# Attention outputs leave PSUM once a head: one 128x512 copy and one 256 KB transfer in place of four 128x128 copies and four 64 KB transfers

### Which function is being tuned?

```python
q = _fq_sym(q, axis=-1)                      # 16 heads of 16 columns, 2048 queries
k = _fq_sym(k, axis=-1)                      # 2048 keys
v = _fq_sym(v, axis=2)
attn = jnp.einsum('bhqd,bhkd->bhqk', q, k)
attn = jax.nn.softmax(attn.astype(jnp.float32), axis=-1)
attn = _fq_unsigned(attn, axis=-1)           # counts of 0 to 255
out = jnp.einsum('bhqk,bhkd->bhqd', attn, v)
out = jnp.transpose(out, (0, 2, 1, 3)).reshape(B, N, C)
return out @ Wp + bp
```

### What does the change do?

A bank of `psO` now holds a whole head: 16 tiles, four groups of 128 columns side by side. VectorE copies the bank once a head, 23 steps after the head's first tile began; SyncE's queue stores it with one transfer, 26 steps after. `saved` has two slots of 512 columns in place of four of 128. The last two heads keep their way, with their own function.

```diff
@@ -997,13 +997,14 @@
     RING = 4
     GROUP = 4
     HELD = 4
-    SAVED = 4
+    SAVED = 2
     LOAD_AT, WIDEN_AT, SCALE_AT = 8, 6, 12
     LOADS = 6
     FETCH_AT, LATE_FETCH_AT = 13, 17
     QUADS = P // GROUP
-    MOVE_LAG = 16
+    MOVE_LAG = 26
     SAVE_AT, SAVE_LAG = 3, 11
+    HEAD_SAVE_AT, HEAD_SAVE_LAG = 7, 23
     sq = sb("c_sq", [P, 2, TILES, 2])
     scores = sb("c_scores", [P, 2, TOKENS])
     counts = sb("c_counts", [P, RING, TOKENS], I16)
@@ -1012,10 +1013,11 @@
     row = sb("c_row", [P, RING, 3])
     sums = sb("c_sums", [P, 2, PER_PAIR])
     all_sums = sb("c_all_sums", [P, PAIRS, PER_PAIR])
-    saved = sb("c_saved", [P, SAVED, P])
+    saved = sb("c_saved", [P, SAVED, BLK])
     inverse = sb("c_inverse", [P, CH, TILES, HEADS // CH, HD])
     oT = sb("c_oT", [P, 2, CH, P])
-    DIRECT = (HEADS - 2) * TILES // GROUP
+    INDIRECT = HEADS - 2
+    DIRECT = INDIRECT * TILES
     sc = ctx.enter_context(ExitStack())
     psS = sc.enter_context(nc.psum_tensor("c_psS", [P, 2, HALFW], F32))
     psP = sc.enter_context(nc.psum_tensor("c_psP", [P, 2, BLK // P, P], F32))
@@ -1068,15 +1070,17 @@
 
             def weigh(b, j):
                 n, pair, q, place, u, i = at(b, j)
-                bank = j // GROUP % 2
-                if j % GROUP == 0 and (not isinstance(n, int) or n >= 2 * GROUP):
-                    pe.wait_ge(s["o_saved"], b * (PER_BODY // GROUP) + j // GROUP - 1)
+                direct = isinstance(n, int) and n >= DIRECT
+                bank = j // (GROUP if direct else TILES) % 2
+                if direct and j % GROUP == 0:
+                    pe.wait_ge(s["o_saved"], INDIRECT - 1 + (n - DIRECT) // GROUP)
+                elif j % TILES == 0 and (not isinstance(n, int) or n >= 2 * TILES):
+                    pe.wait_ge(s["o_saved"], b * (PER_BODY // TILES) + j // TILES - 1)
                 pe.wait_ge(s["p_back"], n + 1)
                 if place == 0:
                     pe.wait_ge(s["v_loaded"], pair + 1)
-                direct = isinstance(n, int) and n >= DIRECT * GROUP
                 rows = slice(P - QUADS, P) if direct else slice(QUADS * (j % GROUP), QUADS * (j % GROUP + 1))
-                t0 = j % GROUP * P if direct else 0
+                t0 = (j % GROUP if direct else j % TILES // GROUP) * P
                 pe.wait_ge(s[f"d_tr{j % RING}"], (b * (PER_BODY // RING) + j // RING + 1) * 16)
                 for c in range(TILES):
                     turned = countsT[:, j % RING, c // 2, :, c % 2] if c < 2 * PAIRED else countsD[:, j % RING, c - 2 * PAIRED, :]
@@ -1167,14 +1171,14 @@
 
         @block.sync
         def _(sp):
-            def move(m):
-                sp.wait_ge(s["o_saved"], m + 1)
-                sp.dma_start(out_d[m * GROUP:(m + 1) * GROUP].rearrange("a d t -> (a d) t"), saved[:, m % SAVED, :]).then_inc(s[f"o_moved{m % SAVED}"], 16)
+            def move(h):
+                sp.wait_ge(s["o_saved"], h + 1)
+                sp.dma_start(out_d[h * TILES:(h + 1) * TILES].rearrange("(g a) d t -> (a d) g t", a=GROUP),
+                             saved[:, h % SAVED, :].rearrange("p (g t) -> p g t", t=P)).then_inc(s[f"o_moved{h % SAVED}"], 16)
 
             def fetch(h):
                 r0 = h % (HEADS // CH) * HD
-                for slot in range(SAVED):
-                    sp.wait_ge(s[f"o_moved{slot}"], (h + 1) * 16)
+                sp.wait_ge(s[f"o_moved{h % SAVED}"], (h // SAVED + 1) * 16)
                 sp.dma_start(headsT[r0:r0 + HD, h // (HEADS // CH), :].rearrange("p (i t) -> p i t", i=TILES),
                              out_d[h * TILES:(h + 1) * TILES].rearrange("i d t -> d i t")[0:HD]).then_inc(s["o_back_in"], 16)
 
@@ -1190,8 +1194,8 @@
                 load_queries(sp, 0, r, slice(TOKENS // 2, TOKENS), "q_late")
             for n in range(HEADS * TILES):
                 pair, place = n // PER_PAIR, n % PER_PAIR
-                if n % GROUP == 0 and MOVE_LAG <= n < MOVE_LAG + DIRECT * GROUP:
-                    move((n - MOVE_LAG) // GROUP)
+                if (n - MOVE_LAG) % TILES == 0 and MOVE_LAG <= n < MOVE_LAG + DIRECT:
+                    move((n - MOVE_LAG) // TILES)
                 if place == FETCH_AT and pair >= 2:
                     fetch(2 * pair - 4)
                     fetch(2 * pair - 3)
@@ -1257,25 +1261,28 @@
                     take(b, j, 1)
                     if place == 2 and (not first or j > PER_PAIR):
                         keep_sums(b, j - place - 1)
-                    if j % GROUP == SAVE_AT and (not first or j >= SAVE_LAG):
-                        save(b, j - SAVE_LAG)
-
-            def save(b, j):
-
-                m = b * (PER_BODY // GROUP) + j // GROUP
-                dve.wait_ge(s["pv_done"], m * GROUP + GROUP)
-                if isinstance(m, int) and m >= DIRECT:
-                    t0 = m % (TILES // GROUP) * BLK
-                    target = headsT[P - QUADS:P, CH - 1, t0:t0 + BLK]
-                    if m < DIRECT + TILES // GROUP:
-                        nc.vector.tensor_copy(target, psO[P - QUADS:P, j // GROUP % 2, :]).then_inc(s["o_saved"], 1)
-                    else:
-                        dve.wait_ge(s["o_saved"], m)
-                        nc.vector.tensor_tensor(target, psO[P - QUADS:P, j // GROUP % 2, :], target, ALU.add).then_inc(s["o_saved"], 1)
-                    return
-                if not isinstance(m, int) or m >= SAVED:
-                    dve.wait_ge(s[f"o_moved{j // GROUP % SAVED}"], (b * (PER_BODY // GROUP // SAVED) + j // GROUP // SAVED) * 16)
-                nc.vector.tensor_copy(saved[:, j // GROUP % SAVED, :], psO[:, j // GROUP % 2, 0:P]).then_inc(s["o_saved"], 1)
+                    if j % TILES == HEAD_SAVE_AT and (not first or j >= HEAD_SAVE_LAG) and not (isinstance(n, int) and n >= DIRECT + HEAD_SAVE_LAG):
+                        save_head(b, j - HEAD_SAVE_LAG)
+                    if j % GROUP == SAVE_AT and isinstance(n, int) and n >= DIRECT + SAVE_LAG:
+                        save_direct(n - SAVE_LAG)
+
+            def save_head(b, j):
+
+                dve.wait_ge(s["pv_done"], b * PER_BODY + j + TILES)
+                if not isinstance(b, int) or b * PER_BODY + j >= SAVED * TILES:
+                    dve.wait_ge(s[f"o_moved{j // TILES % SAVED}"], (b * (PER_BODY // TILES // SAVED) + j // TILES // SAVED) * 16)
+                nc.vector.tensor_copy(saved[:, j // TILES % SAVED, :], psO[:, j // TILES % 2, :]).then_inc(s["o_saved"], 1)
+
+            def save_direct(n):
+                m = (n - DIRECT) // GROUP
+                dve.wait_ge(s["pv_done"], n + GROUP)
+                t0 = m % (TILES // GROUP) * BLK
+                target = headsT[P - QUADS:P, CH - 1, t0:t0 + BLK]
+                if m < TILES // GROUP:
+                    nc.vector.tensor_copy(target, psO[P - QUADS:P, m % 2, :]).then_inc(s["o_saved"], 1)
+                else:
+                    dve.wait_ge(s["o_saved"], INDIRECT + m)
+                    nc.vector.tensor_tensor(target, psO[P - QUADS:P, m % 2, :], target, ALU.add).then_inc(s["o_saved"], 1)
 
             def keep_sums(b, j):
 
@@ -1302,17 +1309,17 @@
             with dve.Fori(1, BODIES - 1) as b:
                 steps(b, False)
             steps(BODIES - 1, False)
-            save(BODIES, -2 * GROUP)
+            save_direct(HEADS * TILES - 2 * GROUP)
             keep_sums(BODIES, -1)
             dve.wait_ge(s["summed"], PAIRS)
             nc.vector.tensor_copy(heads_inverse(PAIRS - 1), inverse_sums(PAIRS - 1)).then_inc(s["r_wide"], 1)
             dve.wait_ge(s["biased"], TILES + CH)
             dve.wait_ge(s["o_back_in"], (HEADS - 2) * 16)
-            dve.wait_ge(s["o_saved"], HEADS * TILES // GROUP - 1)
+            dve.wait_ge(s["o_saved"], INDIRECT + 2 * TILES // GROUP - 1)
             for i in range(3 * GROUP):
                 residual(i)
-            save(BODIES, -GROUP)
-            dve.wait_ge(s["o_saved"], HEADS * TILES // GROUP)
+            save_direct(HEADS * TILES - GROUP)
+            dve.wait_ge(s["o_saved"], INDIRECT + 2 * TILES // GROUP)
             for i in range(3 * GROUP, TILES + 1):
                 residual(i)
     sc.close()
```

More of the change, by code:

```diff
@@ L864, in stage_attention @@
         "quantised q_rows rows_tr rows_back rows_out0 rows_out1 rows_out2 rows_out3 consts q_in0 q_in1 q_late v_loaded scored0 scored1 s_taken bias_ready exp_done "
-        "p_tr p_back pv_done summed d_tr0 d_tr1 d_tr2 d_tr3 o_saved o_moved0 o_moved1 o_moved2 o_moved3 o_back_in r_wide o_tr o_back out_done added scale_ready biased").split()}
+        "p_tr p_back pv_done summed d_tr0 d_tr1 d_tr2 d_tr3 o_saved o_moved0 o_moved1 o_back_in r_wide o_tr o_back out_done added scale_ready biased").split()}
     def load_queries(sp, pair, r, tokens, ready):
```

### What did one profiled run look like?

The page is one execution under the profiler, slowest core; times in us unless marked ns, Lnnn a source line. Parts: engine busy times, 40 slices in busy tenths (PEclk is TensorE's granted clock), DMA queues, the critical chain, the costliest instruction groups (busy, mean ns, idle before and its releaser), DMA issues. The chain is left out here.

```text
span 1729.6 us, 34504 instructions
## 1 busy us (share of the span) xinstructions
PE 1443.6 (83%) x11624; PEld 979.4 (57%) x11624; DVE 1313.3 (76%) x2954; ACT 859.4 (50%) x1382; POOL 425.0 (25%) x663
## 2 busy tenths in 40 slices
PE   3578988999877888888877888888899999999990
PEld 1233456777764455555544545555755578888870
DVE  7879869787868999999989999999782134443346
ACT  5401311111115999989888989899121123333330
POOL 0046013232324311111111111111007623334440
PEclk9689999999998899999999999999999999999995
DMA  4140199000025999999999999999223356477767
GB/s 122 49 146 1 44 299 130 16 13 20 13 62 126 170 176 180 179 184 180 190 151 186 173 184 171 186 167 167 80 74 151 106 185 200 159 258 229 267 217 252
DMA packets 546911, 253.53 MB, mean 147 GB/s; under 512 B 466225, under 2 KB 529842, under 8 KB 545362
## 3 DMA queue, kind: packets, MB, share of 16 engines
q1 hardware_dynamic: 518850, 220.75, 61.2%
q0 software_dynamic: 8976, 24.65, 3.7%
q10 hardware_dynamic: 18944, 6.29, 1.7%
HBM read 131.47 MB, written 59.10 MB: 110 GB/s over the span
## 5 line engine op out<-in xcount | busy, mean ns | idle before, releaser
L1250 DVE TENSOR_SCALAR_CACHE_REDUCE c_scores<-c_psS,c_sq 128x1024 f32<-128x1024 f32 x256 | 313.4, 1277 | 20.7 <-PE c_psS L1056 20.4
L1250 DVE TENSOR_SCALAR_CACHE_REDUCE ctxT<-c_psS,c_sq 128x1024 f32<-128x1024 f32 x256 | 313.3, 1276 | 3.1 <-ACT c_counts L1218 1.4
L1056 PE MATMUL c_psS<-c_kh,c_qh 48*128 48x512 bf16 x1024 | 201.8, 396 | 108.3 <-DVE c_scores L1250 58.5
L1218 ACT ACTIVATE c_counts<-c_scores,c_row 128x2048 int16<-128x2048 f32 x128 | 255.5, 1996 | 18.4 <-DMA c_countsD<-c_counts 15.4
L1218 ACT ACTIVATE c_counts<-ctxT,c_row 128x2048 int16<-128x2048 f32 x128 | 255.3, 1995 | 12.8 <-DMA c_countsD<-c_counts 8.3
L1083 PE MATMUL c_psO<-c_countsD,c_vh 128*32 128x128 f16 x3072 | 216.4, 221 | 1.4 <-issue 1.4
L1149 POOL TENSOR_SCALAR c_row<-c_row 128x1 f32<-128x1 f32 x256 | 73.9, 289 | 554.9 <-DVE c_scores L1250 289.6
L1083 PEld LDWEIGHTS c_psO<-c_countsD,c_vh 128*32 128x32 f16 x3072 | 185.2, 97 | 1.6 <-issue 1.6
L1761 PE MATMUL d_psH<-d_colsT,d_wide 128*128 128x128 f32 x1476 | 185.6, 276 | 0.1
L1761 PEld LDWEIGHTS d_psH<-d_colsT,d_wide 128*128 128x128 f32 x1476 | 173.9, 189 | 0.6 <-issue 0.5
L1056 PEld LDWEIGHTS c_psS<-c_kh,c_qh 48*128 48x128 bf16 x1024 | 48.5, 93 | 211.4 <-DVE c_scores L1250 99.7
(11 more groups left out here) (261 smaller groups left out, 2264.8 us busy)
## 6 DMA issues: line engine op xcount, KB each, us to landing
d_wide<-in_wide_d SPq DMA_DIRECT2D x123, 624.0 KB
d_xn_all<-sorted_x SPq DMA_DIRECT2D x123, 130.0 KB
sorted_x<-zeros SPq DMA_DIRECT2D x1, 15744.0 KB, 59.6
ctxT<-sorted_y SPq DMA_DIRECT2D x16, 512.0 KB
c_qh<-c_qT SPq DMA_DIRECT2D x14, 384.0 KB, 5.1
keys<-pk_packed ACTq DMA_DIRECT2D x16, 256.0 KB, 3.0
c_qT<-c_staged SPq DMA_DIRECT2D x16, 256.0 KB, 2.9
c_countsD<-c_counts SPq DMA_TRANSPOSE x256, 4.1
```

What stands on the lines that cost most here:

```text
L1056: nc.tensor.matmul(psS[:, half, r * BLK:(r + 1) * BLK], qh[rows, q, u, i * P:(i + 1) * P], kh[rows, q, u, half * BLK:(half + 1) * BLK], st ...
L1218: nc.scalar.activation(counts[:, j % RING, :], score_row(j), ACT.Exp, bias=row[:, j % RING, 2:3], scale=-1.0, accum_out=sums[:, q, place:p ...
L1250: nc.vector.tensor_scalar(score_row(j)[:, half * HALFW:(half + 1) * HALFW], psS[:, half, :], sq[:, q, i, u:u + 1], None, ALU.mult, ALU.min ...
```

### How long did it take before?

| | |
|---|---|
| median of the runs | 1732.2 us (1730.02 to 1732.36) |
| the profiled execution's own time | 1731.35 us |
| its span | 1729.6 us |
| VectorE busy over the span | 1313.3 us (76%) |
| 660 to 740 us: VectorE, ScalarE, TensorE busy | 79.73, 75.19, 67.09 of 80.00 us |
| 600 to 1150 us: VectorE idle for TensorE's scores, before a take to `c_scores` | 15.2 us, 10 times |
| 600 to 1150 us: ScalarE's exponential idle for a DMA transpose | 23.8 us, 23 times |
| 600 to 1150 us: TensorE's weighing idle for a DMA transpose | 11.2 us, 11 times |
| 600 to 1150 us: busy share of the 16 DMA engines, SyncE's queue | 105.3% |

### Faster or slower?

Change in run time: -0.36%.

The changed kernel takes 1726.69 us (median of 15 runs, 1722.62 to 1732.81) against 1732.36 us (median of 15, 1727.61 to 1737.56). The ratio is 0.9964, 95% interval 0.9954 to 0.9975, which is 6.2 us less (4.3 to 8.0). The time lies inside the range on record, 1.7 us above its lower edge, but the likeliest case was "no change", and the sum behind it was off by 6 us.

What follows compares the result with a forecast made beforehand. VectorE was taken to bound the attention loop; -2.6 us for copies and +2.4 for stalls came near nothing, leaning to a small gain as ScalarE recovers 0.2 us a step. Forecast 1731.5 us, between 1725 and 1740.

Steps and rivals of the forecast that it cites:

- no change: Whole kernel: time within 0.2% of the kernel before, chance 0.45; faster by over 0.2% had 0.27, slower 0.28.
- The copies' term: VectorE's stream in the attention loop: 56 narrow copies at 0.20 us become 14 wide at 0.62, a gain of 2.6 us.
- the stalls' term: VectorE idle in the attention loop when large stores meet query loads on SyncE's queue: +2.4 us in the sum.
- VectorE sets the pace: Attention loop, 660 to 740 us: VectorE busy 79.73 of 80.00 us, so whatever leaves its stream shortens the loop.
- The single transfer costs 1.8 to 3 us of stalls: SyncE's queue: 256 KB lands after 4 to 5 us, the transpose behind about 2 us later; six meetings idle VectorE 1.8 to 3.
- Every second store meets a query load at place 10: Place 10 of a pair: store and 384 KB query load share a step; six meetings at 0.3 to 0.5 us of VectorE idle.
- The strongest way to the other side: Attention loop: each large store delays transposes past ScalarE's and TensorE's reserve, 1 us for each of 14 heads, 1743 us.
- The reserve it counted on: Attention loop: what ScalarE and TensorE hold against late transposes; ScalarE was said to recover 0.2 us a step.

### Why was the prediction right in its range and wrong in its sum?

The forecast was 1731.5 us, between 1725 and 1740; measured are 1726.69. The width of the range held it, 1.7 us above the lower edge: the sum was -2.6 us for the copies and +2.4 us for stalls, near nothing, and a gain of over 0.2% had a chance of 0.27. The copies' term was right in VectorE's own stream; the stalls' term had the wrong sign.

**VectorE sets the pace, and the copies give it back 2.6 us.** Right in VectorE's stream, and only partly shown in the kernel's time. The wide copy costs 0.61 us from start to start (0.62 forecast), so 56 x 0.20 became 14 x 0.61, 2.7 us less. With the wide copy alone, and four transfers a head as before, the kernel was 3.3 us faster (1.0 to 5.7). With every wide copy made twice it was 8.7 us slower (5.4 to 11.9) than the changed kernel for 8.4 us of copies; there, though, stalls behind the double copies and smaller stalls elsewhere made up part of the sum. And beside the joined transfer the wide copies brought nothing that was measured: with it, narrow copies gave ratios of 0.9935 and 0.9959, wide ones 0.9964 and 0.9959.

**The single transfer costs 1.8 to 3 us of stalls.** This is the step that failed, in size and in sign. The forecast took a store's cost from its bytes: 4 to 5 us to landing for 256 KB, between 2.4 us for 64 KB and 5.7 for a load of 384 KB. Measured are 3.1 and 3.3 us in the two traces of the changed kernel (4.1 us in the one with every copy made twice). And it looked only at the one large transfer that comes, not at the four small ones that go. Each of those held SyncE's queue, on which every step's transpose is issued, for 0.6 to 1.0 us, and of the eight in a pair of heads three stood at places 12, 16 and 20 of its 32 steps (places), among the key loads and fetches. There that queue has little to spare: at the last key loads two transposes and a key load take 4.28 of the 4.82 us of two steps. So the term was a gain.

**The main cause of the measured 6.2 us is that 42 transfers leave SyncE's queue.** It is enough by itself. With the transfer joined and all 56 narrow copies kept, the kernel was 11.3 us faster (7.8 to 14.7). With those narrow copies and the 256 KB cut into four transfers on SyncE's queue, at the same step, it was as slow as before (ratio 1.0002, 0.9991 to 1.0014). With the 56 small transfers kept and only issued from GpSimd's queue it was 9.5 us faster (7.3 to 12.0). The way from there to the end of the kernel: late transposes hold up TensorE's weighing, that holds up the scores, and VectorE stands. TensorE's waits for transposes fell from 11.2, 14.9 and 14.8 us (three traces with 56 stores and narrow copies) to 9.8 and 9.3 in the changed kernel, 7.5 with the transfer alone and 8.0 with the stores on GpSimd. How the 6.2 us divide inside the changed kernel is less sure: set against the wide copy with four small stores a head, joining them is worth 2.9 to 3.8 us (ratios 0.9964 and 0.9959 against 0.9981), at the edge of the noise.

The Trainium skill, "DMA: Bandwidth & Descriptors", section "Issuing engines are not separate DMA queues", says that issuing from another engine saves only the sequencer's time to start a transfer, "which is usually small relative to the DMA itself". The trace has 0.6 to 1.0 us of a landing of 2.4, and here that time was enough for 9.5 us, on a queue whose transposes a later stage waits for. In the Trainium skill, the same page's section "Anatomy of one DMA — SWDGE (gpsimd) path" puts a fixed cost of about 2.0 us on a transfer issued from GpSimd, next to its bytes at 436 GB/s. By that an estimate is 2.2 us for 64 KB and 2.6 for 256 KB. The landings from SyncE's queue, 2.4 and 3.1 us, are near it, nearer than the forecast's 4 to 5; the 64 KB issued from GpSimd took 3.6 us.

**Every second store meets a query load at place 10, and six such meetings cost time.** Wrong. VectorE loses 0.4 us at places 10 to 15 of the six middle pairs, where 1.8 to 3 were forecast. The forecast had put TensorE's 11.2 us of waits for transposes at that query load; in the trace of the kernel before none falls while VectorE is at places 10 to 15, and 7.6 of them fall at place 19. Even at place 18, among the key loads, the large store kept a gain of 7.1 us.

**The strongest way to the other side, 1 us of stall for each of 14 heads, 1743 us.** It did not come: TensorE's and ScalarE's waits for transposes fell, from 11.2 and 23.8 us to 9.8 and 21.8. The reserve it counted on was a little smaller than said: after a stall ScalarE's exponentials start 2.26 us apart (933.04, 935.30) in place of 2.41, so it recovers 0.15 us a step and not 0.2.

**What is left open.** The parts don't add up. With the joined transfer, narrow copies were at least as fast as wide ones (ratios 0.9935 and, with the store later, 0.9959, against 0.9964 and 0.9959), and their traces show a shorter loop: 645.7 and 647.7 us against 650.8 and 649.8. The difference stands at places 16 to 21: 3.6 us lost with narrow copies against 10.8 and 9.6 with wide ones. A part can be argued: where transposes set the time, VectorE comes to the stall earlier by the copies it no longer makes on the way (at places 11, 15 and 19, 0.6 us a pair, 3.6 us for six) and only waits longer, so those copies were free before; the wide ones stand at places 7 and 23, where VectorE waits for nothing. The other 2.4 to 3.6 us are not explained, and the intervals of the times overlap, so it is not shown that the wide copy spoils anything. The kernel with every wide copy made twice gives a hint: there TensorE stood behind the copies, its granted clock fell to 0.50, and VectorE lost 8.5 us two or three steps later. With one wide copy that stall is 0.3 us in both traces, so the hint falls short of the difference. It was also not separated whether a small store delays the transposes by the time of its issue, or by its place ahead of them in the queue; moving it to GpSimd takes both away, and sends it 1 to 3 steps earlier.

### What carries over to other kernels?

Count the instructions on a DMA queue before you count its bytes. Where a queue carries something that an engine waits for in every step, look in its timeline for the stretch where the issues stand back to back, and take out of it whatever can be joined or issued by an idle engine; a share of the span does not show this, as SyncE's queue waits for others during more than half of the loop (295 us of 550 before the change). When an engine stands idle for another, follow the wait to its first link: VectorE's wait for scores was a wait for a transpose. And an engine's saved time is worth its full length only at places where that engine sets the pace; time added in one long piece can cost more, as the engine that it feeds stands meanwhile.

### What did the hardware show that was not expected?

- A wait of 1.96 us on TensorE was followed by a granted clock of 0.50 for the 4 us from 934 to 938, and VectorE stood another 0.91 us behind it. Two 128x512 copies in a row on VectorE (1.2 us) were followed by the same clock with no late transfer before it: TensorE had been busy 0.65 of 2.00 us.
- A transfer of 64 KB holds SyncE's queue for 0.87 us in the median when it stands between transposes, and 0.44 us when four of them stand together (with the gaps between them and some longer ones, 2.66 us for the four shown). Though cheaper so, four together at once gained nothing.
- Each trace shows VectorE standing 3 to 5 us at the first tile of the loop's third body, while TensorE's row says "issue", whatever the variant.
